# Selective scan of a Mamba layer: eight scans with the kept state as initial value in place of one scan over padded segments

## The chip, the cores and the metric

The kernel runs on one core of a Trainium2 chip. TensorE does matrix products and transposes, VectorE and GpSimd elementwise work (VectorE also the scans), ScalarE activations, SyncE issues transfers. The metric is device time in microseconds for the whole program: 6917.26 us, the median of 2 runs (6914.42 to 6920.11).

## The reference

One layer on x of shape (2, 512, 64, 64), that is 2 sequences of 4096 tokens with 512 channels, in float32: a Mamba block and then a mixture of 8 experts (top 2, with a capacity), each with its normalisation and residual. What the change touches is the selective scan of the Mamba block, over 1024 inner channels with 16 states each:

```python
def step(h, inp):
    u_t, d_t, b_t, c_t = inp
    dA = jnp.exp(d_t[..., None] * A)
    dBu = (d_t * u_t)[..., None] * b_t[:, None, :]
    h = dA * h + dBu
    y = jnp.einsum('bdn,bn->bd', h, c_t)
    return (h, y)
```

It runs over the 4096 tokens of a sequence, from h = 0; then y + u * D_skip is multiplied by silu(z) and goes through the output projection.

## The kernel before

The program has four phases with a barrier of all engines between them: A (normalisation, input projection, convolution), B (the selective scan, output projection, normalisation, logits), C (routing) and D (the experts). All five engines run a program of their own, in the order written, and wait for each other by semaphores that count up.

Phase B walks over 16 steps q of 256 tokens (TC). In each it treats the 2 sequences b, each a group of 8 units c of 128 inner channels (the partitions), and each unit in two halves h of 8 states (HN). There are so 16 x 2 x 8 = 256 units and m = 0 to 511 halves. For a half:

- ScalarE (`decays`, L866) writes dA = exp(delta * A) in 8 activations of 256 columns into the buffer dA[h]. That buffer has 8 segments of SEG = 257 columns; the first column of each is zero for good (L1397), so that a single scan over all 2056 columns starts afresh at each segment's head.
- GpSimd (`input_u`, L562) makes delta * u once per unit; VectorE (`move_du`, L1406) copies it into PSUM as du_ps.
- VectorE (`inputs`) fills dbu, a region of PSUM laid out like dA: the carry L1417 writes the 8 kept states of the step before into the 8 head columns, and L1421 writes du * B into the other 256 columns of each segment.
- VectorE (`scan`, L1432) runs one tensor_tensor_scan over 2056 columns, h = dA * h + dbu, from the constant 0.0, into one of four buffers hb.
- ScalarE (`keep_state`, L858) copies the last column of each segment of hb into `state`.
- GpSimd (`times_c`, L570) multiplies hb by C in place, TensorE (`sums`, L1103) transposes and adds the 8 states, ScalarE (L882) copies the sum out, TensorE (L1115) turns it back, and VectorE (`gate`, L1443) multiplies it with z.

On VectorE the order is set by hand in `group_b` (L1467): scan of a half, then the inputs of the next half (ahead of the first half of a unit also its du copy), then, after second halves, the gate of the unit two back, and now and then statistics (L1451, L1458) and logits (L1464). A scan counts up B_scanned; on it wait keep_state, the next inputs (dbu is read by the scan) and the loads of B and C of a later group. B_state_kept, counted by keep_state, lets GpSimd multiply by C; the carry waits for it too, for the count of 32 halves before. The scan waits for B_carried, B_started (L1421), B_decays and, because hb has four buffers, for the sums of the half four back.

Of the kernel before, what the change touches and what calls it, by code (L numbers as in the profile page):

```python
# [16 lines left out]
ALU = mybir.AluOpType  # L17
# [3 lines left out]
P = 128  # L21
# [48 lines left out]
def at_least(eng, sem, value):  # L70

    if isinstance(value, int) and value <= 0:
        return
    eng.wait_ge(sem, value)


def metaformer_layer(nc, x, x_tok, ln_w, ln_b, in_wT, conv_w, conv_b, xp_wT, dt_wT, dt_b, A_log, D_skip,
                     out_wT, gate_wT, gate_b, w1, b1, w2, b2, out):
    NB, DIM, L = x.shape
# [3 lines left out]
    CI = DI // P  # L83
# [12 lines left out]
    HN = NS // 2  # L96
    SEG = TC + 1
# [8 lines left out]
    with ExitStack() as ctx:  # L106
        sems = {}

        def sem(name):
            if name not in sems:  # L110
                sems[name] = ctx.enter_context(nc.semaphore(name))
            return sems[name]
# [3 lines left out]
        banks = ctx.enter_context(nc.psum_tensor("banks", [P, 8 * 512], F32))  # L116
# [51 lines left out]
        state = arena.take(NB * CI * NS).rearrange("p (b c n) -> p b c n", b=NB, c=CI)  # L168
# [15 lines left out]
        dA = [arena.take(HN * SEG) for _ in range(2)]  # L184
        hb = [arena.take(HN * SEG) for _ in range(4)]
# [15 lines left out]
        dbu = banks[:, 0:HN * SEG].rearrange("p (n t) -> p n t", n=HN)  # L201
        one = banks[:, HN * SEG:HN * SEG + 1]
# [41 lines left out]
        def seg(t):  # L244
            return t.rearrange("p (n t) -> p n t", n=HN)
# [1055 lines left out]
        def _(dve):  # L1301
# [107 lines left out]
            def inputs(q, b, c, h):  # L1409

                n = NB * CI * q + CI * b + c
                m = 2 * n + h
                if c == 0 and h == 0:
                    dve.wait_ge(sem(f"B_bc_loaded{b}"), 32 * BC_PIECES * (q + 1))
                at_least(dve, sem("B_scanned"), m)
                at_least(dve, sem("B_state_kept"), m + 1 - 2 * NB * CI)
                dve.tensor_tensor(dbu[:, :, 0], one.broadcast_to([P, HN]), state[:, b, c, h * HN:(h + 1) * HN],  # L1417
                                  ALU.mult).then_inc(sem("B_carried"), 1)
                if h == 0:
                    dve.wait_ge(sem("B_du_moved"), n + 1)  # L1420
                dve.tensor_tensor(dbu[:, :, 1:SEG],  # L1421
                                  du_ps.rearrange("p (o t) -> p o t", o=1).broadcast_to([P, HN, TC]),
                                  Brep[b][:, h * HN:(h + 1) * HN, :], ALU.mult).then_inc(sem("B_started"), 1)

            def scan(q, b, c, h):
                m = 2 * (NB * CI * q + CI * b + c) + h
                at_least(dve, sem("B_summed"), m - 3)
                dve.wait_ge(sem("B_carried"), m + 1)
                dve.wait_ge(sem("B_started"), m + 1)
                dve.wait_ge(sem("B_decays"), m + 1)  # L1430

                dve.tensor_tensor_scan(hb[(2 * c + h) % 4], dA[h], banks[:, 0:HN * SEG], 0.0, ALU.mult, ALU.add)\  # L1432
                    .then_inc(sem("B_scanned"), 1)

            def gate(q, b, c):

# [30 lines left out]
            def group_b(q, b, first, last):  # L1467
                for c in range(CI):
                    for h in range(2):
                        s = 2 * c + h  # L1470
                        scan(q, b, c, h)
                        if h == 0:
                            inputs(q, b, c, 1)
                        elif c < CI - 1:
                            move_du(q, b, c + 1)
                            inputs(q, b, c + 1, 0)
                        elif not last:
                            move_du(*after(q, b), 0)
                            inputs(*after(q, b), 0, 0)
                        if not first_pair(q) and s in DVE_LOGITS:  # L1480
                            keep_logits(q - 1, b, DVE_LOGITS.index(s))
                        if h == 1:
                            if c >= 2:
                                gate(q, b, c - 2)
                            elif not first:
                                gate(*before(q, b), CI - 2 + c)
                        if not first and s in DVE_STATS:
                            statistics(*before(q, b), DVE_STATS.index(s))
                            if s == DVE_STATS[-1]:
                                aggregate(*before(q, b))  # L1490
# [321 lines left out]
```

## Time and profile before

| | us |
|---|---|
| median of 2 runs | 6917.26 |
| the profiled execution | 6913.23 |
| its span | 6911.5 |

| engine | busy us | share of the span |
|---|---|---|
| PE (TensorE matmul) | 5140.1 | 74% |
| DVE (VectorE) | 5023.2 | 73% |
| ACT (ScalarE) | 3634.7 | 53% |
| POOL (GpSimd) | 3594.1 | 52% |

The shares are averages over the four phases. In the page's 40 slices VectorE is at 9 tenths in those of phase B, and TensorE in those of phase D. A group's row gives its count, its busy time, the mean time of one and the idle time of the engine just ahead of it, with what ended most of that. Records of neighbours on one engine can overlap in time, so that durations alone do not add up to a stretch; start times do.

### The profile page before, as it was taken

The page shows a single profiled execution, that of the slowest core. Times are in us where ns is not written, and L with a number is a line of the kernel's source. Part 1 is how long each engine was busy: PE and PEld are TensorE (multiplying, and loading weights), DVE is VectorE, ACT ScalarE, POOL GpSimd, SP SyncE. Part 2 cuts the span into 40 slices and gives each one's busy share as a digit, 9 for nine tenths or more (in the row PEclk, how much of TensorE's full clock was granted, in tenths as well). Part 3 has the DMA queues.
Part 4 walks back from the last instruction along what each step waited for, and adds up shares of the span by engine and source line. Part 5 has one row for each costly group of instructions (what it writes and reads, how often), then busy time and mean ns, then how long its engine had stood idle before and what let it go on. Part 6 is the DMA issues. An engine that isn't in the chain of part 4 may idle for free.

```text
span 6911.5 us, 81954 instructions
## 1 busy us (share of the span) xinstructions
PE 5140.1 (74%) x27178; PEld 4223.1 (61%) x27178; DVE 5023.2 (73%) x4107; ACT 3634.7 (53%) x7638; POOL 3594.1 (52%) x1671
## 2 busy tenths in 40 slices
PE   6999974666666656576656566665189999999999
PEld 5666653455545554555445445554078898889888
DVE  5666648999999999999999999997843223322332
ACT  3333336767676767777777777773013333333332
POOL 1111117888888888888888888885201111111111
PEclk9999986777787778777877777777599999999999
DMA  2222232222222222222222222221102112211220
GB/s 88 94 93 87 93 111 51 67 68 67 69 69 68 70 63 71 63 73 64 73 64 70 60 75 63 75 63 43 43 19 70 46 48 75 73 45 48 75 70 7
DMA packets 385307, 454.72 MB, mean 66 GB/s; under 512 B 30387, under 2 KB 312115, under 8 KB 384530
## 3 DMA queue, kind: packets, MB, share of 16 engines
q1 hardware_dynamic: 364946, 414.84, 21.0%
q0 software_dynamic: 20096, 36.68, 2.8%
q8 instruction: 126, 2.06, 0.1%
q14 instruction: 139, 1.14, 0.1%
HBM read 332.12 MB, written 122.88 MB: 66 GB/s over the span
## 4 chain that ended last, share of the span: by engine, by line
PE 28%; issue 19%; DVE 18%; POOL 17%; DMA 1%; POOLq 0%; DVEq 0%; SPq 0%; ACT 0%; ACTq 0%
POOL buffer L570 9%; DVE banks L1421 8%; DVE buffer L1432 6%; PE banks L1276 4%; PE banks L1258 4%; PE banks L1277 4%; PE banks L1278 4%; PE banks L1260 4%; PE banks L1259 4%; POOL buffer L585 3%; POOL buffer L562 2%; DMA buffer<-z_d 1%; POOL buffer L578 1%; POOL buffer L590 1%; POOL buffer L623 1%
## 5 line engine op out<-in xcount | busy, mean ns | idle before, releaser
L570 POOL TENSOR_TENSOR buffer<-buffer 128x2048 f32<-128x2048 f32 x512 | 2135.8, 4173 | 427.3 <-ACT buffer L858 407.5
L1432 DVE TENSOR_TENSOR_SCAN buffer<-buffer,banks 128x2056 f32<-128x2056 f32 x512 | 2268.6, 4431 | 30.1 <-DVE banks L1421 6.2
L866 ACT ACTIVATE buffer<-buffer 128x256 f32<-128x256 f32 x4096 | 1685.2, 495 | 3.2 <-issue 2.6
L1103 PE MATMUL banks<-buffer 128*128 128x128 f32 x8192 | 1372.6, 340 | 101.6 <-POOL buffer L570 101.0
L1103 PEld LDWEIGHTS banks<-buffer 128*128 128x128 f32 x8192 | 1296.4, 182 | 176.4 <-POOL buffer L570 121.0
L1421 DVE TENSOR_TENSOR banks<-banks,buffer 128x2048 f32<-128x2048 f32 x512 | 1174.8, 2295 | 0.3 <-issue 0.2
L1115 PE MATMUL banks<-buffer 128*128 128x128 f32 x512 | 161.3, 414 | 1196.3 <-DVE buffer L1443 1191.8
L715 POOL DMA_INDIRECT out_dram<-buffer x80 | 130.4, 1630 | 1584.0 <-DVE buffer L1737 1213.1
L980 ACT ACTIVATE buffer<-banks,buffer 128x256 f32<-128x256 f32 (+1 forms) x640 | 296.2, 465 | 1198.5 <-PE banks L1260 1198.4
L1115 PEld LDWEIGHTS banks<-buffer 128*128 128x128 f32 x512 | 69.0, 189 | 1314.2 <-DVE buffer L1443 1250.8
L1258 PE MATMUL banks<-buffer 128*128 128x256 f32 (+1 forms) x2560 | 713.9, 279 | 3.9 <-issue 2.4
L1260 PE MATMUL banks<-buffer 128*128 128x256 f32 (+1 forms) x2560 | 713.3, 279 | 0.0
L1259 PE MATMUL banks<-buffer 128*128 128x256 f32 (+1 forms) x2560 | 712.6, 278 | 0.0
L1713 DVE TENSOR_TENSOR buffer<-buffer 128x512 fp32r<-128x512 f32 (+1 forms) x320 | 215.2, 673 | 654.9 <-ACT buffer L984 654.9
L1276 PE MATMUL banks<-buffer 128*128 128x512 f32 (+1 forms) x1280 | 508.4, 397 | 0.0
L1278 PE MATMUL banks<-buffer 128*128 128x512 f32 (+1 forms) x1280 | 505.1, 395 | 0.0
L1277 PE MATMUL banks<-buffer 128*128 128x512 f32 (+1 forms) x1280 | 505.0, 395 | 0.0
L1733 DVE TENSOR_TENSOR buffer<-banks,buffer 128x512 f32<-128x512 f32 x80 | 55.2, 690 | 610.9 <-PE banks L1278 610.9
L1258 PEld LDWEIGHTS banks<-buffer 128*128 128x128 f32 x2560 | 483.7, 189 | 6.5 <-issue 2.6
L1259 PEld LDWEIGHTS banks<-buffer 128*128 128x128 f32 x2560 | 483.7, 189 | 1.7
L1260 PEld LDWEIGHTS banks<-buffer 128*128 128x128 f32 x2560 | 484.4, 189 | 0.0
L531 POOL TENSOR_TENSOR buffer<-buffer 128x1024 f32<-128x1024 f32 x32 | 76.9, 2402 | 767.3 <-PE banks L1037 329.4
(199 smaller groups left out, 9123.5 us busy)
## 6 DMA issues: line engine op xcount, KB each, us to landing
buffer<-xdbl_d SPq DMA_DIRECT2D x256, 384.0 KB, 7.0
buffer<-in_w SPq DMA_DIRECT2D x64, 1024.0 KB, 7.6
z_d<-buffer SPq DMA_DIRECT2D x32, 1024.0 KB, 6.2
u_d<-buffer SPq DMA_DIRECT2D x32, 1024.0 KB, 6.0
buffer<-xdbl_d SPq DMA_DIRECT2D x128, 256.0 KB, 4.6
buffer<-u_d SPq DMA_DIRECT2D x256, 128.0 KB, 2.1
buffer<-z_d SPq DMA_DIRECT2D x256, 128.0 KB, 2.1
buffer<-in_x SPq DMA_DIRECT2D x32, 512.0 KB, 4.6
```

Source lines behind the costliest of these rows:

```text
L570: pool.tensor_tensor(hv, hv, Crep[b][:, h * HN:(h + 1) * HN, :], ALU.mult)\
L866: ins = act.activation(seg(dA[h])[:, n, 1:SEG], delta[b][:, c, :], ACT.Exp, scale=A_neg[:, c * NS + h * HN + n:c * NS + h * HN + n + 1])
L980: act.activation(h_lo[:, h, 0:n], up_ps[h % 3][:, 0:n], ACT.Gelu, bias=b1_s[:, h:h + 1]).then_inc(sem("D_gelu"), 1)
L1103: ins = pe.matmul(yT_ps[:, a * P:(a + 1) * P], seg(hb[(2 * c + h) % 4])[:, k, 1 + a * P:1 + (a + 1) * P], ident, start=False, stop=(h == 1 ...
L1258: pe.matmul(o, hi, x_hi_r[xb][:, kk, 0:n], start=(kk == 0), stop=False)
L1259: pe.matmul(o, hi, x_lo_r[xb][:, kk, 0:n], start=False, stop=False)
L1260: ins = pe.matmul(o, lo, x_hi_r[xb][:, kk, 0:n], start=False, stop=(kk == KD - 1))
L1276: pe.matmul(ps, hi, w2_hi_r[:, h, :], start=(h == 0), stop=False)
L1277: pe.matmul(ps, hi, w2_lo_r[:, h, :], start=False, stop=False)
L1278: ins = pe.matmul(ps, lo, w2_hi_r[:, h, :], start=False, stop=(h == HM - 1))
L1421: dve.tensor_tensor(dbu[:, :, 1:SEG], du_ps.rearrange("p (o t) -> p o t", o=1).broadcast_to([P, HN, TC]), Brep[b][:, h * HN:(h + 1) * HN, ...
L1432: dve.tensor_tensor_scan(hb[(2 * c + h) % 4], dA[h], banks[:, 0:HN * SEG], 0.0, ALU.mult, ALU.add)\
```

## The change

Each half has eight scans of 256 columns in place of the one of 2056. Each takes one segment of dA and dbu without its head column, and its initial value is not the constant 0.0 but the column of `state` for that unit and state, one value per partition in SBUF. The carry L1417 and its semaphore go; the wait for B_state_kept moves from `inputs` to `scan`. The last of the eight counts up B_scanned. The layout of the buffers, the zeros in dA's head columns and all other engines' programs stay as they were.

```diff
@@ inputs @@
                 at_least(dve, sem("B_scanned"), m)
-                at_least(dve, sem("B_state_kept"), m + 1 - 2 * NB * CI)
-                dve.tensor_tensor(dbu[:, :, 0], one.broadcast_to([P, HN]), state[:, b, c, h * HN:(h + 1) * HN],
-                                  ALU.mult).then_inc(sem("B_carried"), 1)
                 if h == 0:
                     dve.wait_ge(sem("B_du_moved"), n + 1)
@@ scan @@
                 at_least(dve, sem("B_summed"), m - 3)
-                dve.wait_ge(sem("B_carried"), m + 1)
+                at_least(dve, sem("B_state_kept"), m + 1 - 2 * NB * CI)
                 dve.wait_ge(sem("B_started"), m + 1)
                 dve.wait_ge(sem("B_decays"), m + 1)
 
-                dve.tensor_tensor_scan(hb[(2 * c + h) % 4], dA[h], banks[:, 0:HN * SEG], 0.0, ALU.mult, ALU.add)\
-                    .then_inc(sem("B_scanned"), 1)
+                for n in range(HN):
+                    i = dve.tensor_tensor_scan(seg(hb[(2 * c + h) % 4])[:, n, 1:SEG], seg(dA[h])[:, n, 1:SEG],
+                                               dbu[:, n, 1:SEG], state[:, b, c, h * HN + n:h * HN + n + 1],
+                                               ALU.mult, ALU.add)
+                i.then_inc(sem("B_scanned"), 1)
```

VectorE's program around the second unit of phase B, before. A row is line, operation, target and sources, columns, and the waits; a scan stands in this list under the name SCALAR_TENSOR_TENSOR, `banks` is PSUM. First the du copy, then carry, product and scan of the first half, then those of the second.

```order
L1406 TENSOR_TENSOR banks<-banks,buffer 128x256 [waits B_started,B_du]
L1417 TENSOR_TENSOR banks<-banks,buffer 128x8 [waits B_scanned]
L1421 TENSOR_TENSOR banks<-banks,buffer 128x8x256 [waits B_du_moved]
L1432 SCALAR_TENSOR_TENSOR buffer<-buffer,banks 128x2056 [waits B_decays,B_started,B_carried]
L1417 TENSOR_TENSOR banks<-banks,buffer 128x8 [waits B_scanned]
L1421 TENSOR_TENSOR banks<-banks,buffer 128x8x256
L1432 SCALAR_TENSOR_TENSOR buffer<-buffer,banks 128x2056 [waits B_decays,B_started,B_carried]
```

The same place now; the product is L1418, the scan L1430.

```order
L1406 TENSOR_TENSOR banks<-banks,buffer 128x256 [waits B_started,B_du]
L1418 TENSOR_TENSOR banks<-banks,buffer 128x8x256 [waits B_du_moved,B_scanned]
L1430 SCALAR_TENSOR_TENSOR buffer<-buffer,banks 128x256 [waits B_decays,B_started]
L1430 SCALAR_TENSOR_TENSOR buffer<-buffer,banks 128x256 x7
L1418 TENSOR_TENSOR banks<-banks,buffer 128x8x256 [waits B_scanned]
L1430 SCALAR_TENSOR_TENSOR buffer<-buffer,banks 128x256 [waits B_decays,B_started]
L1430 SCALAR_TENSOR_TENSOR buffer<-buffer,banks 128x256 x7
```

Nothing is put in another order: the carry is gone, its wait for the scan ahead is on the product now, and of the eight scans only the first has waits. The instructions of the four other engines are the same.

## Rows read from the trace of the kernel before

**Rows 1.** Windows view: stretch, span, then busy us (instructions) of each engine, clock, DMA.

```profile
1056.00:4790.00 3734.00, 2333.12 (x11520) 1890.65 (x11521) 3671.93 (x2231) 2642.99 (x6034) 3181.86 (x1388) 0.76 0.25 66
sum 3734.00, PE 2333.12 PEld 1890.65 DVE 3671.93 ACT 2642.99 POOL 3181.86; mean PE 2333.12 PEld 1890.65 DVE 3671.93 ACT 2642.99 POOL 3181.86
```

**Rows 2.** VectorE's groups, 1056 to 4790 us: count, busy us, mean ns, idle before.

```profile
L1432 DVE TENSOR_TENSOR_SCAN buffer<-buffer,banks 128x2056 f32<-128x2056 f32 x512 | 2268.6, 4431 | 30.1 <-DVE banks L1421 6.2 <-PE banks L1103 0.4
L1421 DVE TENSOR_TENSOR banks<-banks,buffer 128x2048 f32<-128x2048 f32 x512 | 1174.8, 2295 | 0.3 <-issue 0.2
...
L1406 DVE TENSOR_TENSOR banks<-banks,buffer 128x256 f32<-128x256 f32 x256 | 104.2, 407 | 55.3 <-POOL buffer L562 55.3
L1417 DVE TENSOR_TENSOR banks<-banks,buffer 128x8 f32<-128x8 f32 x512 | 86.1, 168 | 28.6
```

**Rows 3.** VectorE's timeline: start us, duration us, line, operation; two halves.

```profile
2420.85 4.44 DVE L1432 TENSOR_TENSOR_SCAN buffer<-buffer,banks 128x2056 f32<-128x2056 f32 x1
2425.21 0.41 DVE L1406 TENSOR_TENSOR banks<-banks,buffer 128x256 f32<-128x256 f32 x1
2425.52 0.16 DVE L1417 TENSOR_TENSOR banks<-banks,buffer 128x8 f32<-128x8 f32 x1
2425.65 2.30 DVE L1421 TENSOR_TENSOR banks<-banks,buffer 128x2048 f32<-128x2048 f32 x1
...
2428.19 4.42 DVE L1432 TENSOR_TENSOR_SCAN buffer<-buffer,banks 128x2056 f32<-128x2056 f32 x1
2432.74 0.17 DVE L1417 TENSOR_TENSOR banks<-banks,buffer 128x8 f32<-128x8 f32 x1
2432.82 2.29 DVE L1421 TENSOR_TENSOR banks<-banks,buffer 128x2048 f32<-128x2048 f32 x1
2435.20 4.44 DVE L1432 TENSOR_TENSOR_SCAN buffer<-buffer,banks 128x2056 f32<-128x2056 f32 x1
```

**Rows 4.** Single lines, the two lengths of scan: duration ns min/median/max, first and last start.

```profile
L1432 DVE TENSOR_TENSOR_SCAN buffer<-buffer,banks x512: 4417/4436/4437, 1059.2 to 4782.7; 128x2056 f32<-128x2056 f32 x171
L1596 DVE TENSOR_TENSOR_SCAN buffer<-buffer,banks x2: 1219/1220/1220, 4979.5 to 4982.4; 128x512 f32<-128x512 f32 x2
```

**Rows 5.** Single lines, 512 columns with a constant or a per-partition value.

```profile
L1613 DVE SCALAR_TENSOR_TENSOR buffer<-buffer x2: 692/692/692, 4989.9 to 4997.0; 128x512 f32<-128x512 f32 x2
L1350 DVE SCALAR_TENSOR_TENSOR buffer<-buffer x384: 750/752/2869, 90.3 to 985.7; 128x512 f32<-128x512 f32 x192
L1547 DVE TENSOR_SCALAR buffer<-buffer x1: 426/426/426, 4881.1 to 4881.1; 128x512 f32<-128x512 f32 x1
L1737 DVE TENSOR_SCALAR buffer<-buffer x80: 482/486/489, 5114.8 to 6902.7; 128x512 f32<-128x512 f32 x72, 76x512 f32<-76x512 f32 x8
L1346 DVE TENSOR_SCALAR buffer<-buffer x128: 539/542/2624, 89.7 to 983.5; 128x512 f32<-128x512 f32 x128
```

**Rows 6.** VectorE's timeline, neighbours where the second doesn't wait for the first.

```profile
5014.81 0.82 DVE L1654 TENSOR_TENSOR buffer<-buffer 128x640 f32<-128x640 f32 x1
5015.56 0.82 DVE L1655 TENSOR_TENSOR buffer<-buffer 128x640 f32<-128x640 f32 x1
...
633.80 0.75 DVE L1350 SCALAR_TENSOR_TENSOR buffer<-buffer 128x512 f32<-128x512 f32 x1
634.47 0.54 DVE L1346 TENSOR_SCALAR buffer<-buffer 128x512 f32<-128x512 f32 x1
...
5198.22 0.14 DVE L1728 COPY buffer<-buffer 128x1 int32<-128x1 int32 x1
5198.28 0.14 DVE L1730 COPY buffer<-buffer 128x1 f32<-128x1 f32 x1
```

**Rows 7.** Waits view: who waited for whom, us in total, times, longest.

```profile
ACT buffer L858 <- DVE buffer L1432: 682.1, 349, 6.8
```

**Rows 8.** Timelines of VectorE and GpSimd around 636 us.

```profile
635.04 4.35 DVE L1350 SCALAR_TENSOR_TENSOR buffer<-buffer 128x512 f32<-128x512 f32 x3
...
636.45 2.40 POOL L531 TENSOR_TENSOR buffer<-buffer 128x1024 f32<-128x1024 f32 x1 [42.15 <-PE banks L1037]
```

## The prediction, on record before the change was run

> **What bounds the kernel now.** I read the busy shares by stretch first. The change touches only the scan stage, which runs from about 1056 to 4790 us; there VectorE is busy 3671.93 of 3734.00 us, GpSimd 3181.86, ScalarE 2642.99 and TensorE 2333.12 [rows 1]. The reader is to see an engine that is busy 98% of the stage. Next the groups of VectorE in that stage: the scan takes 2268.6 us in 512 instructions, the product ahead of it (L1421) 1174.8, the carry that writes the kept state into the heads of the segments (L1417) only 86.1. The idle time beside them is 55.3 us in one wait at the stage's start (L1406), 30.1 ahead of the scans and 28.6 ahead of L1417 [rows 2]. So almost nothing but VectorE's own instructions sets the stage's length: 3734 us / 512 is 7.29 us per half of a unit, and a microsecond added to each half is 512 us on the end. Last, VectorE's order of time over two halves [rows 3]: what stands there tells which part of a short instruction is really on the path, since neighbours overlap (the next one starts before the record of the one ahead ends).
>
> **What the carry gives back.** L1417 goes 512 times at 168 ns [rows 2], but not all of that is path. In a second half it starts at 2432.74 and L1421 follows at 2432.82: 0.08 us on the path. In a first half it starts at 2425.52, while the du copy (L1406, 2425.21 + 0.41) is still running until 2425.62, and L1421, which must wait for that copy's result, starts at 2425.65 [rows 3]. Without the carry L1421 waits for the same copy and starts at the same time: nothing gained. So 256 x 0.085 = 22 us. Bounds: none at all, and the whole 86.1 us of busy time. The gap between a scan's end and the next instruction (28.6 us over 256 second halves, 0.11 each) stays, because L1418 waits for the same scan. The wait for the kept state moves from the carry to the scan; it asks for the state of 32 halves earlier, some 230 us, so it costs nothing, and it would take a ScalarE lagging by that much to uncover it.
>
> **How long one short scan is.** There are scans of two lengths, both with one operand in SBUF and one in PSUM: 2056 columns in 4436 ns and 512 columns in 1220 ns [rows 4]. The slope is (4436 - 1220) / 1544 = 2.083 ns per column, and the fixed part 1220 - 512 x 2.083 = 153 ns. A scan of 256 columns is then 533 + 153 = 687 ns. The eight columns that carried the state go too, and are in that sum.
>
> **The initial value from memory.** The old scan's initial value is the constant 0.0; the new one reads a value per partition. No row shows a scan of that kind, so I take the nearest: scalar_tensor_tensor over 512 columns takes 692 ns with a constant (L1613) and 752 with a per-partition value (L1350); tensor_scalar 426 with a constant (L1547), 486 with one such value (L1737), 542 with two (L1346) [rows 5]. That is 60, 60 and 2 x 58 ns in three pairs, so 60 ns a scan, and 747 ns. Bounds: 0 (the read is hidden behind the scan ahead) and the full 60; I take the full 60, because L1346 starts 0.08 us before the end of the L1350 ahead of it and still takes its whole 0.54 [rows 6], so the read was not hidden there.
>
> **How close the eight follow each other.** They wait for nothing among themselves. An old scan starts at 2420.85, lasts 4.44, and its successor starts at 2425.21, 4.36 later [rows 3], 0.08 before the end. L1654 to L1655 is 0.75 at 0.82 us each, L1350 to L1346 0.67 at 0.75, and L1728 to L1730 0.06 at 0.14 [rows 6]. I take an overlap of 0.083 us, so a pitch of 747 - 83 = 664 ns. Of the fixed 153 ns some 70 remain visible, and the 60 of the initial value. Bounds: no overlap at all (the pitch is 747 ns), and 0.09.
>
> Here the Trainium skill speaks against the change. "VectorE: DVE Perf Modes", in the section on the TRN2 errata, has it that the latency of SBUF is paid between instructions and not within one, that many small tiles pay it each, and that tiles should have 512 elements or more; its fixed term is 58 cycles, an estimated 60 ns at its 0.96 GHz. The 70 ns that stay visible in the rows agree to some 10 ns. With that figure alone the eight scans would be 0.40 us longer than the one, and the kernel would come out near 7100 us; the 60 ns of the per-partition value are what the rows add to it.
>
> **The sum.** Eight scans in a row: 7 x 664 + 747 = 5395 ns, against 4436: +0.959 us per half, x 512 = +491 us. Minus 22 for the carry: +469. The profiled execution took 6913.23 us (span 6911.5), so 7382; the median of the runs shown, 6917.26, lies 4 us above it, and I predict 7385.
>
> What else could move: nothing that I find. The scans' last result comes 0.96 us later in each half, which ScalarE's keep_state (L858) waits for, 682.1 us over 349 times already [rows 7], and GpSimd's product after it. Per half ScalarE works 5.2 us, GpSimd 6.2 and TensorE 4.6 (busy times of [rows 1] / 512), against a half that grows to about 8.2. All three get more slack, not less. The instructions of the other engines and of the DMA queues, and their order, are the same; the loads wait for whole groups of 16 scans. The extra 3584 instructions per run must be issued too: 0.06 us between two one-column copies [rows 6] bounds that, a tenth of the pitch.
>
> **Rivals.**
> A. *The initial value is read behind the scan ahead*, so that seven of eight scans don't show it: pitch 604, 7 x 604 + 687 = 4915, +0.479 us, x 512 = 245, less 22: 7136, with the median's 4 us 7140. For it: the value was in memory long before and nothing ties it to the scan ahead. Against: L1346 [rows 6]. 14%.
> B. *Scans don't overlap*, each waiting for the last feedback of the one ahead: 8 x 747 = 5976, +1.54, x 512 = 788, less 22: 7680; with a gap of 0.04 us between them 7830. For: the scan is the one operation that feeds its result back. Against: its successor L1406 started 0.08 us early [rows 3]. 8%.
> C. *The initial value contends with GpSimd.* While GpSimd ran L531 for 2.40 us, three L1350 took 4.35 us, of which one alone should take 0.75 [rows 8]; one of them lasted 2869 ns [rows 5]. VectorE stood still for GpSimd's whole instruction. L1350 has two tensors and a per-partition value in SBUF, and the row can't tell which of them was held up. The old scan, with one tensor in SBUF, never exceeded 4437 ns [rows 4] beside a GpSimd that is busy 85% of the stage [rows 1]. If the value is what is held up, scans and GpSimd take turns: 512 x 5.4 + 3182 = 5940 us of stage against 3734, about 9100 in all. "SBUF — State Buffer", "Who interferes with whom", names two SBUF inputs or a two-port mode as what contends with GpSimd, and exempts one input outside those modes; by that rule the new scan is clear unless its initial value counts as an input, which no run here shows. 5%.
> D. *Not slower:* the fixed part and the read vanish between chained scans, so that they follow at 533 ns, their columns alone: 7 x 533 + 747 = 4478, +0.042, x 512 = 22, which the carry's 22 cancels: 6917. It decides from a pitch of about 570 down, where the sum is +138 us. For: the columns are 96% of the old scan. Against: every pair in [rows 6] keeps 60 to 80 ns. 5%.
> The forecast itself has 68%.
>
> **Range and chances.** The forecast's own range is 7300 to 7450 (overlap 0.09 to 0.07, carry 86 to 0). To hold 8 in 10 I reach down to A and a little above: 7120 to 7480; B, C and D, 18%, lie outside. A difference of about 2%, 138 us, is what a measurement of this kernel can tell from no change. The forecast, A, B and C all lie more than that above the time before, D within it: slower 0.95, same 0.04, faster 0.01.
>
> **What would show it.** In the changed profile: 4096 scans of 256 columns at 747 ns (687 if the read is free), starting 0.66 us apart (0.60 in A, 0.75 or more in B, 0.53 in D); single scans of microseconds next to GpSimd's products would be C. L1418 keeps 2295 ns, directly behind the last scan in second halves and behind the du copy in first ones. VectorE stays above 97% busy over a stage of some 4200 us, the waits of L858 grow, and the stages before 1056 us and after 4790 keep their lengths. The prediction is wrong if the stage grows by other than 430 to 530 us, or if VectorE has idle time between the scans of a half.

## The result and the profile after

The changed kernel takes 7292.26 us (median of 2 runs, 7289.69 to 7294.84) against 6917.26: 1.0542 times the time before, 95% interval 1.0516 to 1.0567, or 375 us more. The forecast was 7385, in a range of 7120 to 7480; of the 469 us that its sum added, 375 came.

The scan stage by the windows view (stretch, span, then busy us and instructions of each engine, clock, DMA):

```profile
1056.00:5173.00 4117.00, 2323.80 (x11534) 1890.68 (x11535) 4042.13 (x5303) 2649.49 (x6048) 3193.58 (x1390) 0.75 0.24 60
```

It answers to [rows 1]: VectorE is still busy 98% of the stage, the other engines have the same work in 4117 us in place of 3734, and the 383 us that the stage gained are the whole difference of the two profiled executions (7294.84 and 6913.23), but for what the stages beside it vary. ScalarE's keep_state now waits 1139.3 us for scans where it waited 682.1 [rows 7], as the prediction said. VectorE's groups in that stage:

```profile
L1430 DVE TENSOR_TENSOR_SCAN buffer<-buffer,banks 128x256 f32<-128x256 f32 x4096 | 2667.1, 724 | 27.8 <-ACT buffer L866 10.2 <-issue 4.9 <-DVE banks L1418 2.6
L1418 DVE TENSOR_TENSOR banks<-banks,buffer 128x2048 f32<-128x2048 f32 x512 | 1177.4, 2300 | 36.4
...
L1406 DVE TENSOR_TENSOR banks<-banks,buffer 128x256 f32<-128x256 f32 x256 | 104.2, 407 | 55.3 <-POOL buffer L562 55.3
```

Against [rows 2] the scans grew from 2268.6 to 2667.1 us of busy time, the carry's 86.1 are gone, and the product kept its time. A scan takes 724 ns on average where 747 was forecast. The order of time, which answers to [rows 3]:

```profile
2502.28 0.41 DVE L1406 TENSOR_TENSOR banks<-banks,buffer 128x256 f32<-128x256 f32 x1
2502.79 2.30 DVE L1418 TENSOR_TENSOR banks<-banks,buffer 128x2048 f32<-128x2048 f32 x1
...
2505.33 5.21 DVE L1430 TENSOR_TENSOR_SCAN buffer<-buffer,banks 128x256 f32<-128x256 f32 x8
2510.57 2.30 DVE L1418 TENSOR_TENSOR banks<-banks,buffer 128x2048 f32<-128x2048 f32 x1
2512.91 5.21 DVE L1430 TENSOR_TENSOR_SCAN buffer<-buffer,banks 128x256 f32<-128x256 f32 x8
2518.04 0.41 DVE L1406 TENSOR_TENSOR banks<-banks,buffer 128x256 f32<-128x256 f32 x1
```

Eight scans take 5.21 us where one took 4.436: 0.774 x 512 = 396 us. In second halves the product starts 0.03 us after the last scan's end, where before the carry stood between and 0.21 us passed (2428.19 + 4.42 to 2432.82). In first halves it now starts 0.10 us after the du copy's end (2502.69), where it was 0.03; the reason is read below, at the version that keeps the long scan. The single line over the eight scans of the half at 2505.33, and over all 4096 (duration ns min/median/max):

```profile
L1430 DVE TENSOR_TENSOR_SCAN buffer<-buffer,banks x8: 723/726/741, 2505.3 to 2509.8; 128x256 f32<-128x256 f32 x8
...
L1430 DVE TENSOR_TENSOR_SCAN buffer<-buffer,banks x4096: 710/722/751, 1064.7 to 5167.3; 128x256 f32<-128x256 f32 x196
```

The longest of the half, 741, is its first (2505.33), which starts while the gate ahead of it still runs; the first of the next half (2512.91) starts after the product's end and takes 748. The seven behind a first one are shorter. And no scan exceeds 751 ns, beside a GpSimd that is busy 3193.58 of the 4117 us.

Two waits stand out. The waits view of VectorE in that stage (total us, times, longest), and the timeline at one of the first kind:

```profile
DVE buffer L1430 <- ACT buffer L866: 10.2, 13, 0.9
DVE buffer L1430 <- issue: 4.9, 29, 0.2
```

```profile
2600.85 1.29 ACT L866 ACTIVATE buffer<-buffer 128x256 f32<-128x256 f32 x3
...
2601.44 0.41 DVE L1443 TENSOR_TENSOR buffer<-banks,buffer 128x256 f32<-128x256 f32 x1
...
2602.60 0.75 DVE L1430 TENSOR_TENSOR_SCAN buffer<-buffer,banks 128x256 f32<-128x256 f32 x1 [0.75 <-ACT buffer L866]
```

The view names ScalarE's exponentials, but these ended at 2602.14, 0.46 us before the scan began, so it was something else. The scan that waits is the first after the logits and the gate that close a step's second group, and such waits recur every 257 us (2089.15, 2345.89, 2602.60): it is where VectorE's loop over the steps turns back. The loop's own instructions (L1496) are in the trace, the branch and the first one of the next pass; here those of the changed kernel, then those of one turn of the kernel before:

```profile
L1496 DVEq COMPARE_BRANCH  x1: 63/63/63, 2599.5 to 2599.5; - x1
L1496 DVEq FUSED_REGOPS  x1: 74/74/74, 2602.2 to 2602.2; - x1
...
L1496 DVEq COMPARE_BRANCH  x1: 56/56/56, 2454.7 to 2454.7; - x1
L1496 DVEq FUSED_REGOPS  x1: 74/74/74, 2455.0 to 2455.0; - x1
```

VectorE's queue stands still for 2.8 us there, where it was 0.3. Most of that passes behind the product and the gate, which are still running; some 0.75 us show. The 0.17 us of the other kind come every 128 us, once per group, behind the statistics. Together the two are 15 us, which is as much as the scans' idle time, 27.8 us, lies above the 13.2 of the kernel without the carry that follows below.

### The profile page after: what moved, and what is told of

Its sections match the earlier page's. It is cut to its first block, busy times and chain, and to the rows that moved or that the text cites. A ratio compares the mean times of both kernels' runs of the same rounds, so it can differ in the third digit from the quotient of the medians.

```text
span 7292.7 us, 85193 instructions
## 1 busy us (share of the span) xinstructions
PE 5137.5 (70%) x27178; PEld 4228.9 (58%) x27178; DVE 5394.1 (74%) x7179; ACT 3635.9 (50%) x7638; POOL 3599.2 (49%) x1671
## 4 chain that ended last, share of the span: by engine, by line
DVE 49%; PE 32%; issue 13%; POOL 4%; ACT 1%; DVEq 1%; DMA 0%; SPq 0%; POOLq 0%; ACTq 0%
DVE buffer L1430 30%; DVE banks L1418 8%; PE banks L1258 4%; PE banks L1276 4%; PE banks L1260 4%; PE banks L1277 4%; PE banks L1278 4%; PE banks L1259 4%; DVE buffer L1350 3%; POOL buffer L570 2%; PE banks L1044 2%; DVE buffer L1346 1%; DVE buffer L1443 1%; PE banks L1035 1%; DVE banks L1406 1%
## 5 line engine op out<-in xcount | busy, mean ns | idle before, releaser
L1430 DVE TENSOR_TENSOR_SCAN buffer<-buffer,banks 128x256 f32<-128x256 f32 x4096 | 2667.1, 724 | 27.8 <-ACT buffer L866 10.2
L1103 PE MATMUL banks<-buffer 128*128 128x128 f32 x8192 | 1347.3, 337 | 24.5 <-POOL buffer L570 24.2
L1115 PE MATMUL banks<-buffer 128*128 128x128 f32 x512 | 162.8, 417 | 1651.4 <-DVE buffer L1443 1642.8
L1418 DVE TENSOR_TENSOR banks<-banks,buffer 128x2048 f32<-128x2048 f32 x512 | 1177.4, 2300 | 36.4
L858 ACT ACTIVATE buffer<-buffer 128x8 f32<-128x8 f32 x512 | 109.5, 214 | 1140.8 <-DVE buffer L1430 1139.3
```

What stands on the lines that cost most here:

```text
L1103: ins = pe.matmul(yT_ps[:, a * P:(a + 1) * P], seg(hb[(2 * c + h) % 4])[:, k, 1 + a * P:1 + (a + 1) * P], ident, start=False, stop=(h == 1 ...
L1418: dve.tensor_tensor(dbu[:, :, 1:SEG], du_ps.rearrange("p (o t) -> p o t", o=1).broadcast_to([P, HN, TC]), Brep[b][:, h * HN:(h + 1) * HN, ...
L1430: i = dve.tensor_tensor_scan(seg(hb[(2 * c + h) % 4])[:, n, 1:SEG], seg(dA[h])[:, n, 1:SEG], dbu[:, n, 1:SEG], state[:, b, c, h * HN + n:h ...
```

## Experiments

**The short scan without the value.** The changed kernel with a constant as initial value; it leaves the kept state out:

```diff
-    i = dve.tensor_tensor_scan(..., dbu[:, n, 1:SEG], state[:, b, c, h * HN + n:h * HN + n + 1], ...)
+    i = dve.tensor_tensor_scan(..., dbu[:, n, 1:SEG], 0.0, ...)
-    at_least(dve, sem("B_state_kept"), m + 1 - 2 * NB * CI)
```

> The changed kernel with the constant 0.0 as initial value of all eight scans: the kept state is left out, all else stays. It separates the read of the value per partition from the shortness of the scan. The changed kernel's scans take 722 ns where 747 was forecast. Theory 1: the read costs 35 ns in a scan and the fixed part is the 153 ns that the two long scans gave. Then a scan here takes 687 ns, the pitch is about 604, and the time falls by 8 x 512 x 35 ns = 143 us to 7149. Theory 2: the read costs its 60 ns as in other operations and the fixed part of a short scan is only 128: 662 ns, pitch 579, 246 us less, 7046.

7041.75 us (median of 4 runs), 1.0178 times before, 1.0161 to 1.0195. Single line, all scans and those of one half, and that half in the timeline:

```profile
L1429 DVE TENSOR_TENSOR_SCAN buffer<-buffer,banks x4096: 657/661/691, 1064.7 to 4915.2; 128x256 f32<-128x256 f32 x196
...
L1429 DVE TENSOR_TENSOR_SCAN buffer<-buffer,banks x8: 659/660/687, 2500.3 to 2504.4; 128x256 f32<-128x256 f32 x8
...
2500.29 4.73 DVE L1429 TENSOR_TENSOR_SCAN buffer<-buffer,banks 128x256 f32<-128x256 f32 x8
```

The median is theory 2's 662 to the nanosecond or so, and its time. So the value costs 722 - 661 = 61 ns, all of it on the path (250 us between the two kernels, 4096 x 61 ns). But the first scan of the half took 687, which is what the two long scans gave. The fixed part is 153 ns for the one that starts alone, and 128 for the others.

**The price of the value on a long scan.** The kernel before with a value per partition:

```diff
-    dve.tensor_tensor_scan(hb[(2 * c + h) % 4], dA[h], banks[:, 0:HN * SEG], 0.0, ALU.mult, ALU.add)
+    dve.tensor_tensor_scan(hb[(2 * c + h) % 4], dA[h], banks[:, 0:HN * SEG],
+                           state[:, b, c, h * HN:h * HN + 1], ALU.mult, ALU.add)
```

> The kernel before, its long scan of 2056 columns given a value per partition in place of 0.0 (the zeros at the segments' heads make it of no effect): only the price of the read, 512 times. Theory 1 (35 ns): the scan takes 4471 ns, the kernel 18 us more, 6935. Theory 2 (60 ns): 4496 ns, 31 us more, 6948.

6952.1 us (4 runs), 1.0050 times before, 1.0033 to 1.0067: 33 us more than the 6918.61 beside it.

```profile
L1432 DVE TENSOR_TENSOR_SCAN buffer<-buffer,banks x512: 4479/4497/4499, 1058.6 to 4813.6; 128x2056 f32<-128x2056 f32 x171
```

4497 against 4436 [rows 4]: 61 ns again. Theory 1, which put the 25 missing nanoseconds on the value, is out.

**The carry alone.** The kernel before without it; the kept state is left out here too:

```diff
-    at_least(dve, sem("B_state_kept"), m + 1 - 2 * NB * CI)
-    dve.tensor_tensor(dbu[:, :, 0], one.broadcast_to([P, HN]), state[...], ALU.mult).then_inc(sem("B_carried"), 1)
-    dve.wait_ge(sem("B_carried"), m + 1)
+    dve.memset(dbu[:, :, 0], 0.0).then_inc(sem("B_set_up"), 1)   # once, ahead of the stage
```

> The kernel before without the carry: the head columns are set to zero once, so the kept state is left out. It gives the carry's price. The forecast's term: 22 us less, 6895, from second halves alone. Rival, by the whole busy time: 86 us less, 6831. Second rival, from the changed kernel's order of time, where the product in first halves starts 0.10 us after the du copy's end and not 0.03: first halves lose 0.07 us each, second ones gain 0.18, some 28 us less, 6889.

6880.94 us (4 runs), 0.9948 times before, 0.9931 to 0.9964: 38 us less. Timeline of VectorE over two halves:

```profile
2500.07 0.41 DVE L1407 TENSOR_TENSOR banks<-banks,buffer 128x256 f32<-128x256 f32 x1
2500.59 2.30 DVE L1419 TENSOR_TENSOR banks<-banks,buffer 128x2048 f32<-128x2048 f32 x1
...
2503.72 4.42 DVE L1429 TENSOR_TENSOR_SCAN buffer<-buffer,banks 128x2056 f32<-128x2056 f32 x1
2508.18 2.30 DVE L1419 TENSOR_TENSOR banks<-banks,buffer 128x2048 f32<-128x2048 f32 x1
2510.51 4.44 DVE L1429 TENSOR_TENSOR_SCAN buffer<-buffer,banks 128x2056 f32<-128x2056 f32 x1
```

Between a scan's end and the product 0.04 us pass in place of 0.21, between product and scan 0.03 (2510.48 to 2510.51) in place of 0.09, and in first halves between du copy and product 0.11 in place of 0.03: -0.17 - 0.06 + 0.08 = -0.15 us per unit, x 256 = -38. The forecast had counted the 0.08 from carry to product alone. The waits on either side of the carry went with it, which none of the expectations had in full.

**Eight short scans, carry kept, no value.** One scan per padded segment:

```diff
-    dve.tensor_tensor_scan(hb[...], dA[h], banks[:, 0:HN * SEG], 0.0, ALU.mult, ALU.add)
+    for n in range(0, HN, 1):
+        piece = slice(n * SEG, (n + 1) * SEG)
+        i = dve.tensor_tensor_scan(hb[...][:, piece], dA[h][:, piece], banks[:, piece], 0.0, ALU.mult, ALU.add)
```

> The kernel before with its carry and its padded segments, but one scan per segment of 257 columns from the constant 0.0: eight short scans without a value read per partition, the computation complete. Theory 1: 689 ns a scan, pitch 606, eight take 4.93 us against 4.44, 253 us more than before, 7170. Theory 2: 664 ns, pitch 581, 4.73 us, 151 us more, 7068.

7087.08 us (4 runs), 1.0240 times before, 1.0223 to 1.0257.

```profile
L1434 DVE TENSOR_TENSOR_SCAN buffer<-buffer,banks x4096: 655/661/695, 1069.1 to 4968.0; 128x257 f32<-128x257 f32 x196
...
2507.62 4.74 DVE L1434 TENSOR_TENSOR_SCAN buffer<-buffer,banks 128x257 f32<-128x257 f32 x8
```

Eight take 4.74 us against 4.436. That is 0.304 x 512 = 156 us of the 168 measured; 9.3 are waits at the loop's turn. So of the change's 375 us the cut into eight costs 168 by itself; the value costs some 250, by the first of these runs, and the lost carry gives 38 back, by the third. These add up to 380.

**Four scans of two segments.** The same edit with two segments a piece:

> The kernel before with carry and padded segments, four scans of two segments (514 columns) per half, constant 0.0, the computation complete. Eight such scans of 257 columns took 661 ns each, where the fixed part of two scans that stand alone (153 ns) had given 689. Theory 3: the 26 ns are lost only by a scan that starts behind a running neighbour, whatever its length: three of the four scans take 1071 + 128 = 1199 ns and the first 1224, each further scan costs some 45 ns of path, the half +0.13 us, the kernel 6985. Theory 4: short scans have a smaller fixed part: at 514 columns, the length of the scan that took 1220 alone, all four take 1224, each further one costs 73 ns, the half +0.22, the kernel 7030.

6998.75 us (one run; before, beside it, 6916.1).

```profile
L1434 DVE TENSOR_TENSOR_SCAN buffer<-buffer,banks x2048: 1194/1199/1227, 1059.4 to 4870.8; 128x514 f32<-128x514 f32 x187
```

1199 ns, where a scan of 512 columns that started alone took 1220 [rows 4]: the shorter fixed part is not a matter of length. The time lies 14 us above theory 3's, which had no new waits: the waits view lists 10.0 us ahead of the scans at the loop's turn, and 6.7 ahead of the carry, 14 times 0.5.

**Eight scans that wait for each other.** The changed kernel with a semaphore between them:

```diff
     for n in range(HN):
+        if n > 0:
+            dve.wait_ge(sem("B_piece"), (HN - 1) * m + n)
         i = dve.tensor_tensor_scan(...)
+        i.then_inc(sem("B_piece" if n < HN - 1 else "B_scanned"), 1)
```

> The changed kernel with a semaphore between its eight scans, so that each starts only after the end of the one ahead; the computation complete. Theory 3 (what a neighbour ahead saves): all eight scans take 747 ns, as forecast for one that starts alone (741 was seen for the first of eight), with some 0.04 us between them; the half takes 8 x 0.747 + 7 x 0.04 = 6.26 us in place of 5.21, the kernel 537 us more than the changed one, 7830. Theory 4 (short scans are cheaper in themselves): 722 ns each, 6.06 us, 7725.

7815.41 us (one run). The eight scans of one half:

```profile
L1432 DVE TENSOR_TENSOR_SCAN buffer<-buffer,banks x8: 746/748/749, 2501.5 to 2507.0; 128x256 f32<-128x256 f32 x8
```

All eight take 748 ns, the 747 of the forecast. A scan that starts behind a running scan is recorded 25 ns shorter, and besides starts 0.08 us before that one's end; one that waits loses both. With the four scans of two segments this decides for theory 3 against theory 4. The neighbour's kind matters, which theory 3 did not have: behind the gate the first scan took 741.

**A version that keeps the long scan and loses the carry.** ScalarE copies the kept states into a head column of B's segments, and the product over 257 columns writes the heads itself:

```diff
+    act.activation(Brep[b][:, h * HN:(h + 1) * HN, 0], state[:, b, c, h * HN:(h + 1) * HN], ACT.Copy)
+    dve.wait_ge(sem("B_headed"), m + 1)
     at_least(dve, sem("B_scanned"), m)
-    dve.tensor_tensor(dbu[:, :, 0], ...)
-    dve.tensor_tensor(dbu[:, :, 1:SEG], du_ps ..., Brep[b][:, h * HN:(h + 1) * HN, :], ALU.mult)
+    dve.tensor_tensor(dbu, one_du ..., Brep[b][:, h * HN:(h + 1) * HN, :], ALU.mult)   # one_du: 1.0, then du
```

> A version meant to keep the one long scan and lose the carry, the computation complete: ScalarE copies the 8 kept states into a head column of B's segments ahead of its exponentials, the product L1421 runs over 257 columns per segment with a 1.0 ahead of du, and so writes the heads itself. Without the carry the kernel took 37.7 us less than before (6880.94 against 6918.61); eight more columns per product cost 512 x 8.3 ns = 4 us; ScalarE's 512 further copies of 0.21 us, 108 us of busy time, are hidden if the exponentials stay ahead of the scans, as they were in the kernel before, where no scan waited for them: 6885. Rival: the copies delay the exponentials in the halves in which ScalarE has most to do, in which scans waited 0.75 us for them in the changed kernel, and the gain is halved or gone: 6900 to 6925.

6928.1 us (11 runs), 1.0017 times before, 1.0008 to 1.0026: no gain. Product and scan in VectorE's groups:

```profile
L1438 DVE TENSOR_TENSOR_SCAN buffer<-buffer,banks 128x2056 f32<-128x2056 f32 x512 | 2269.2, 4432 | 33.1 <-ACT buffer L875 9.5
L1429 DVE TENSOR_TENSOR banks<-banks,buffer 128x2056 f32<-128x2056 f32 x512 | 1181.7, 2308 | 60.9
```

The product has 60.9 us of idle time ahead of it (38.4 in the kernel without a carry), the scan 33.1 (13.2), and its busy time grew by 4. Those 47 us are the whole distance between the two kernels. The new wait delays the product although ScalarE has met it: in the halves read the copy starts at 2425.42 and the product that needs it at 2431.83. Elsewhere a scan ends at 2511.75 and the product follows 0.11 us later:

```profile
2507.32 4.43 DVE L1438 TENSOR_TENSOR_SCAN buffer<-buffer,banks 128x2056 f32<-128x2056 f32 x1
2511.86 2.31 DVE L1429 TENSOR_TENSOR banks<-banks,buffer 128x2056 f32<-128x2056 f32 x1
...
L74 DVEq EVENT_SEMAPHORE  x1: 21/21/21, 2511.8 to 2511.8; - x1
```

The third line is the product's wait for the scan (L74 is the helper `at_least`), and it stands as an instruction of VectorE's queue ahead of the product. The trace shows for every instruction which wait it holds itself and which stand ahead of it like this one. Here the product holds the new wait, for the heads, and the one for the scan stands ahead; in the kernel without a carry the product holds the one for the scan. The gaps go by this in the scan stage of all eleven kernels. Where an instruction holds the wait for the neighbour just ahead of it, it starts 0.03 us after that one's end (medians); where this wait stands ahead of it, 0.09 to 0.13 us. So product to scan is 0.03 us in the kernel without a carry and 0.09 here, where the scan holds another wait than the one for the product, and that is the other 10 us ahead of the scans; the 9.5 us named after ScalarE are the 13 waits at the loop's turn again. The carry of the kernel before held the wait for the kept state, and started 0.12 us after the scan; the product of first halves held the one for the du copy then (0.03) and now holds the one for the scan (0.10). No run changed the holder of a wait alone.

**The same without the wait.** The heads of the next half are written between the seventh and the eighth exponential, so that the wait for the eighth covers them:

```diff
     for n in range(HN):
+        if n == HN - 1 and ahead:
+            head(*ahead)
         ins = act.activation(seg(dA[h])[:, n, 1:SEG], delta[b][:, c, :], ACT.Exp, ...)
-    dve.wait_ge(sem("B_headed"), m + 1)
```

> The version with the kept state in the head columns of B's segments, but with no further wait on VectorE; the computation complete. ScalarE writes the next half's heads between the seventh and the eighth exponential of a half, so that the count of the eighth, on which a scan waits anyway, covers them. With a wait of its own ahead of the product that version had 60.9 us idle ahead of the products where the kernel without a carry had 38.4, and 33.1 ahead of the scans against 13.2, and was 12 us slower than before. Theory: the wait's place is what cost it, and the version comes to the 6881 of the kernel without a carry plus 4 us for the wider products, 6885. Rival: it is ScalarE's 108 us of copies or the wider product itself; then it stays near 6920.

6884.08 us (5 runs), 0.9954 times before, 0.9940 to 0.9967. This one beats both kernels, by 32 and 408 us.

```profile
L1441 DVE TENSOR_TENSOR_SCAN buffer<-buffer,banks 128x2056 f32<-128x2056 f32 x512 | 2269.1, 4432 | 12.9
L1432 DVE TENSOR_TENSOR banks<-banks,buffer 128x2056 f32<-128x2056 f32 x512 | 1181.6, 2308 | 36.5
```

The idle times are back at those of the kernel without a carry, and the product holds the wait for the scan again. So neither ScalarE's copies nor the wider product were the cause. The copies also stand in another place here, but those of the version ahead were done some 6 us before they were needed.

**The du copy ahead of the scan.** On top of it, the du copy moved (also that of the next group's first unit), and two waits of the product in the other order:

```diff
+    move_du(q, b, c + 1)      # in second halves
     scan(q, b, c, h)
-    move_du(q, b, c + 1)
     inputs(q, b, c + 1, 0)
@@ inputs @@
-    at_least(dve, sem("B_scanned"), m)
     if h == 0:
         dve.wait_ge(sem("B_du_moved"), n + 1)
+    at_least(dve, sem("B_scanned"), m)
```

> The same, with the du copy of the next unit moved ahead of the scan of the second half, where it stands behind the product and only has to wait for that; and the product of a first half waits for the du copy first and the scan last; the computation complete. In the kernel without a carry the first halves' product starts 0.11 us after the du copy's end, and a second half's product 0.04 after its scan. Theory: from product to product the stretch loses 0.08 us in each unit, 256 x 0.08 = 20 us, 6865. Rival: GpSimd has the du product ready too late for the earlier place, and VectorE waits for it; then no gain, or a loss that shows as idle time ahead of the du copy.

6973.91 us (5 runs), 1.0080 times before, 1.0066 to 1.0093: the rival. VectorE's group of the du copy:

```profile
L1420 DVE TENSOR_TENSOR banks<-banks,buffer 128x256 f32<-128x256 f32 x256 | 110.8, 433 | 155.2 <-POOL buffer L563 145.8
```

Its idle time is 155.2 us where it was 55.4: besides the wait at the stage's start, 53 of the 256 copies now wait for GpSimd's du, 91 us in all. Nor is there a gain where du is ready: the product of a first half now starts 0.10 us after the scan's end (2505.27 to 2505.37), with the wait for the scan ahead of it and not its own, and so the 0.08 us that the theory counted on are lost again.

## Why the prediction was right, and where it was not

- **The bound.** VectorE set the stage before and sets it now; what was added to its instructions came out at the end.
- **The value from memory**, 60 ns by three pairs of other operations: 61 on the long scan, 61 on chained short ones, and 748 - 687 = 61 on short ones that start alone. None of it is hidden, so rival A is out; its 7136 to 7140 is 150 us below the result.
- **The short scan, 747 ns.** This is the step that failed, for seven of eight. The number holds for a scan that starts alone (748, and 687 with a constant). Both lengths in [rows 4] were read at medians of scans that had waited. The scan that starts behind a running scan is 25 ns shorter, and [rows 3, 4] had a hint of it: the old scan behind the gate (2428.19) took 4.42 us, and the least of the line was 4417 against 4436. The term was 491 us and measured 396; 7 x 25 ns x 512 = 90 of the 95 that it was too large.
- **The pitch.** An overlap of 0.083 was taken; (5.21 - 0.722) / 7 = 0.641 us gives 0.081. Rivals B (0.747 or more) and D (0.533) are out. What B would have cost is what the scans that wait for each other show: 7815, between its 7680 and 7830.
- **GpSimd and the value (rival C).** The largest of 4096 scans took 751 ns. The scan with a value per partition is not held up beside GpSimd as L1350 was in [rows 8]. The rule of the Trainium skill ("SBUF — State Buffer", "Who interferes with whom") that one SBUF input outside the two-port modes leaves GpSimd alone agrees, with a value per partition beside that input.
- **The carry**, 22 us: 38 by the run without it. The first halves behaved otherwise than said: the du copy was expected to be followed at the same 0.03 us, and 0.08 are lost there. The gap of 0.11 us behind a scan, which was to stay in second halves, closed to 0.04, and that between product and scan closed too.
- **"Nothing that I find" could move besides.** Some 15 us of waits came, 10 at the turn of VectorE's loop and most of the rest once per group. That the carry gave 16 us more than forecast and the waits took 15 is luck: they cancel.
- **The sum.** 396 - 38 + 15 = 373, against 375 measured. The stage grew by 383 us, which is below the 430 that the prediction had named as the least at which it would still hold, and 7292 lies just under its own narrow range of 7300 to 7450. The direction and the mechanism (the fixed part and the read stay on VectorE's path) held, and so did the wide range, which was stretched down for rival A's sake; the size was a fourth too large.
- **The rule of the Trainium skill on small tiles** ("VectorE: DVE Perf Modes", the section on the TRN2 errata) had its cost in the right place, between the instructions. With the constant the pitch, from one start to the next, is (4.73 - 0.66) / 7 = 0.581 us, so that 48 ns of each scan's fixed part stay on the path, where the 58 cycles of its row for sources in SBUF are an estimated 60. The scan has one source in SBUF and one in PSUM, and for PSUM the same table has 120 cycles, an estimated 125 ns, which the runs do not show on the path.

## What to carry to other kernels

Cutting one long scan into n costs, per further piece, the pitch less its columns: here 48 ns with a constant and 108 with an initial value from memory; it only pays where more than that goes away with it. The 512 little instructions that the cut was to save were worth 38 us, not the 86 of their busy time. To lose such an instruction, let work that runs anyway write its result and let a wait that stands there anyway cover it: with a wait of its own the version was 44 us slower than without, more than the instruction had cost. And read in the trace which wait a busy engine's instruction holds itself: here the gap was shortest where that was the one met last.

## What the runs showed of the hardware that was not expected

- A vector scan that starts behind a running scan is recorded some 25 ns shorter than one that starts after a wait (722 and 748, 661 and 687), apart from the 0.08 us of overlap. Behind the gate it is about 10 ns (741 and 748; 4425 and 4436 for the long scan at 2428.19). What sets the difference is open.
- An additional wait that was already met was not free in one version (products 0.11 us after the scan's end, 0.04 without), and was in another: the changed kernel's scan has one wait more than that of the kernel without a carry, and both start 0.03 us after the product (medians). What goes with the gap in all eleven kernels is which wait the instruction holds itself.
- The 0.75 us at the turn of VectorE's loop occur in the kernels whose instruction queue moved more. The queue's row in the changed kernel's page (packets, MB, share):

```profile
q14 instruction: 220, 1.80, 0.1%
```

  There were 139 packets before, 138 to 140 in the long scan with a value, the kernel without a carry and the last two versions, none of which has these waits, and 203 to 249 in the other kernels, all of which have them. In the trace a packet of this queue runs between the loop's branch and its next instruction in all 13 turns of each of the six kernels with the waits, and in none of the five without. That VectorE waits there for instructions to be fetched fits this, but no run tested it. The loop's length alone does not decide: from turn to turn the trace records 327 instructions of VectorE and its queue in the kernel before, and 294 in the version with a wait for the heads, which has the waits.
